# Moving the gather of each stage's first attention tile, and letting the store of one image's tokens be waited for by the next image

## The edit

`Attend` gets a state `first` for the stage it works in, in place of `ahead`: "half" (layer 0's stages, as before), "full" (layer 1 and experts) or "empty" (mamba and attention). A "full" stage finds its first tile gathered in both halves, as every stage in the loop did before, but gathers nothing for the stage behind it. An "empty" stage finds nothing gathered; GpSimd issues the 36 DMAs of its first tile at the start of the stage (`pool_first`), and at its end gathers the whole first tile of the next stage, as before. The number of indirect DMAs stays the same. Mamba and attention spread their places over all but their last 4 of 64 and last 8 of 256 steps. The store at the end of the attention stage signals a semaphore that lives across images; it is waited for by VectorE in the next image's layer 1, ahead of its first write to `tokens`, or behind the loop. So that the loads at the start of layer 1 don't write `tokens` while it is being stored, the heads are loaded to a view of `xT` and transposed from there. The last image's stages are as before.

```diff
     def pool(self, pool, j, place, third):
-        if self.ahead and j == 0 and place < 4:
+        if self.first != "half" and j == 0 and place < 4:
+            return
+        if self.first == "full" and j == self.count - 1 and place >= 4:
             return
...
+    def pool_first(self, pool):
+        if self.count and self.first == "empty":
+            for half in range(2):
+                self.gather(pool, 0, half, 0, self.UNIT)
+
     def pool_ahead(self, pool):
-        if self.count:
+        if self.count and self.first == "empty":
             self.gather(pool, self.count, 1, 0, self.UNIT)
...
 # attend_finish, ahead of the loop
             attend.sync_last(sp)
+            sp.sem_inc(stored, 16 * LOADS)
...
 # attend_end, behind the loop
+        @block.sync
+        def _(sp):
+            sp.wait_ge(stored, 16 * LOADS)
...
 # layer1_phases
+        heads = xT[:].rearrange("p (t c) -> p t c", c=C)
...
-            load_tokens(sp, xt, heads_out, b, S["heads_loaded"])
+            load_tokens(sp, heads, heads_out, b, S["heads_loaded"])
...
-                    ins = nc.tensor.transpose(ring[n % 2][:, t * P:(t + 1) * P], xt[:, 4 * n + t, :], ident[:])
+                    ins = nc.tensor.transpose(ring[n % 2][:, t * P:(t + 1) * P], heads[:, 4 * n + t, :], ident[:])
...
             dve.wait_ge(S["x_loaded"], 16 * LOADS)
+            if stored:
+                dve.wait_ge(stored, 16 * LOADS)
+                dve.sem_inc(stored, -16 * LOADS)
...
 # layer2_mamba
-        first_places, *beside = more.share(2 * T * 3 / 45, *[1] * (2 * T))
+        first_places, *beside = more.share(2 * T * 3 / 45, *[1] * (2 * T - 4), *[0] * 4)
...
+            more.pool_first(pool)
             for place in first_places:
...
 # layer3_attention
-    beside = more.share(*[1] * (NB * T))
+    beside = more.share(*[1] * (NB * T - 8), *[0] * 8)
...
-            store_tokens(sp, out, xt, b, S["stored"])
-            sp.wait_ge(S["stored"], 16 * LOADS)
+            store_tokens(sp, out, xt, b, stored_later or S["stored"])
+            if not stored_later:
+                sp.wait_ge(S["stored"], 16 * LOADS)
...
         def _(pool):
+            more.pool_first(pool)
             for here in beside:
...
 # build
-                places = (attend.tiles((b + 1) * T + sum(BESIDE[:n]), BESIDE[n], fresh=(n == 0)) for n in range(4))
+                places = (attend.tiles((b + 1) * T + sum(BESIDE[:n]), BESIDE[n], fresh=(n == 0), first=("full", "empty")[n % 2])
+                          for n in range(4))
```

More of the change, by code:

```diff
@@ L585, in __init__, with tiles @@
         self.tile, self.count, self.fresh = 0, 0, False
-        self.again, self.ahead = 0, False
-    def tiles(self, tile, count, fresh=False):
-        self.tile, self.count, self.fresh = tile, count, fresh
+        self.again, self.first = 0, "half"
+    def tiles(self, tile, count, fresh=False, first="half"):
+        self.tile, self.count, self.fresh, self.first = tile, count, fresh, first
         return self
@@ L765, in _, with attend_finish @@
                 attend.scalar(act, *place)
-def attend_finish(nc, attend, table):
+def attend_finish(nc, attend, table, stored):
     attend.tiles(T, 0)
-    attend.table, attend.again, attend.ahead = table, 1, True
+    attend.table, attend.again = table, 1
     with nc.Block() as block:
@@ L787, in _, with attend_end @@
             attend.gather(pool, 0, 1, 0, attend.UNIT)
-def attend_end(nc, attend):
+def attend_end(nc, attend, stored):
     with nc.Block() as block:
+        @block.sync
+        def _(sp):
+            sp.wait_ge(stored, 16 * LOADS)
         @block.gpsimd
@@ L818, in layer0_inputs, with layer1_phases @@
     }
-def layer1_phases(nc, x, heads_out, xt, w, b, mark, more):
+def layer1_phases(nc, x, heads_out, xt, w, b, mark, more, stored):
     LEVELS = (3, 5, 7)
@@ L2003, in layer2_experts_inputs, with layer3_attention @@
     }
-def layer3_attention(nc, xt, out, w, b, mark, more):
+def layer3_attention(nc, xt, out, w, b, mark, more, stored_later):
     AHEAD, LATER = 2, 4
-    beside = more.share(*[1] * (NB * T))
+    beside = more.share(*[1] * (NB * T - 8), *[0] * 8)
     with ExitStack() as stack:
@@ L2585, in build @@
                 layer0_prepare(nc, x, weights, records, table[1], b, row0, b + 1, "b", attend.tiles(b * per + start, per))
-            attend_finish(nc, attend, table[1])
+            tokens_stored = signals.enter_context(nc.semaphore("tokens_stored"))
+            attend_finish(nc, attend, table[1], tokens_stored)
             with nc.sbuf_tensor("tokens", [P, T, C], F32) as tokens, nc.Fori(0, B - 1) as b:
-                places = (attend.tiles((b + 1) * T + sum(BESIDE[:n]), BESIDE[n], fresh=(n == 0)) for n in range(4))
-                layer1_phases(nc, x, heads_out, tokens, first_weights, b, "", next(places))
+                places = (attend.tiles((b + 1) * T + sum(BESIDE[:n]), BESIDE[n], fresh=(n == 0), first=("full", "empty")[n % 2])
+                          for n in range(4))
+                layer1_phases(nc, x, heads_out, tokens, first_weights, b, "", next(places), tokens_stored)
                 layer2_mamba(nc, tokens, aps["l2a"] | tables, "", next(places))
                 layer2_experts(nc, tokens, aps["l2f"] | tables, "", next(places))
-                layer3_attention(nc, tokens, tokens_out, tables, b, "", next(places))
-            attend_end(nc, attend)
+                layer3_attention(nc, tokens, tokens_out, tables, b, "", next(places), tokens_stored)
+            attend_end(nc, attend, tokens_stored)
         alone = attend.tiles(0, 0)
         with nc.sbuf_tensor("last_tokens", [P, T, C], F32) as tokens:
-            layer1_phases(nc, x, heads_out, tokens, first_weights, B - 1, "z", alone)
+            layer1_phases(nc, x, heads_out, tokens, first_weights, B - 1, "z", alone, None)
             layer2_mamba(nc, tokens, aps["l2a"] | tables, "z", alone)
             layer2_experts(nc, tokens, aps["l2f"] | tables, "z", alone)
-            layer3_attention(nc, tokens, tokens_out, tables, B - 1, "z", alone)
+            layer3_attention(nc, tokens, tokens_out, tables, B - 1, "z", alone, None)
         layer3_experts(nc, tokens_out, out, scratch("chosen", (B, EX, N)), aps["l3f"] | tables)
```

## What the kernel has to compute

```python
# layer 0: deformable attention (the "heads"), all four images
x = x + L0(gn(x))          # offsets and masks from a convolution, a bilinear gather of keys and values
                           # at 36 points a token (4 groups x 9 taps, 4 cells each), softmax over the taps,
                           # weighted sum, then a projection (w_proj, b_proj)
# layer 1: focal modulation convolution
x = x + L1(gn(x))
# layer 2: two-way state-space model (mamba), then a top-2 mixture of 8 experts
t = t + mamba(ln(t))
t = t + experts(ln(t))
# layer 3: attention of all tokens with all, then an expert layer that chooses tokens
s = ln(t)
t = t + softmax(s @ s.T) @ s
t = t + L3_experts(ln(t))
```

## The kernel as it stood

| | |
|---|---|
| median of 3 runs | 9420.39 us (9415.83 to 9422.3) |
| the profiled execution, its time | 9425.85 us |
| the profiled execution, its span | 9424.0 us |
| mean granted TensorE clock | 0.861 of full speed |
| TensorE busy | 7288.2 us, 77% |
| VectorE busy | 5633.4 us, 60% |
| GpSimd busy | 5013.5 us, 53% |
| ScalarE busy | 3124.6 us, 33% |
| indirect DMAs issued by GpSimd (line 641) | 4644, 4478.1 us busy, mean 964 ns |

### Its profile

One profiled execution on the slowest core, in us unless ns is written; L12 is line 12 of the kernel. 1 busy time (PEld: TensorE's weight loads), 2 busy tenths in 40 slices (PEclk: granted clock), 3 DMA queues, 4 the chain that ended last, 5 costly groups with the idle time before them and its releaser, 6 DMA issues. The chain is left out here.

```text
span 9424.0 us, 92407 instructions
## 1 busy us (share of the span) xinstructions
PE 7288.2 (77%) x25600; PEld 3847.5 (41%) x25600; DVE 5633.4 (60%) x10172; ACT 3124.6 (33%) x9060; POOL 5013.5 (53%) x5182
## 2 busy tenths in 40 slices
PE   8182828269697698777967978699679798989966
PEld 3031313124464343335643433366434345654434
DVE  3366666556798755667987556689865304552053
ACT  3121212111354243214533432155234204544431
POOL 0577777767576576775766767667667301210000
PEclk9595969679798899888978989799789898989977
DMA  0436363543222234432222344312223410000026
GB/s 27 144 105 178 104 178 103 162 137 127 75 75 77 79 110 127 137 114 69 77 73 88 111 128 142 109 61 78 80 88 111 89 43 13 1 3 1 1 54 206
DMA packets 568768, 868.12 MB, mean 92 GB/s; under 512 B 231360, under 2 KB 392232, under 8 KB 564656
## 3 DMA queue, kind: packets, MB, share of 16 engines
q0 software_dynamic: 223776, 611.36, 21.2%
q1 hardware_dynamic: 344464, 250.60, 9.1%
HBM read 775.68 MB, written 85.93 MB: 91 GB/s over the span
## 5 line engine op out<-in xcount | busy, mean ns | idle before, releaser
L641 POOL DMA_INDIRECT att_got<-table,att_rec x4644 | 4478.1, 964 | 2164.9 <-issue 1294.2
L709 DVE TENSOR_REDUCE att_raw<-att_prod 128x64 f32<-128x2304 f32 x256 | 1049.8, 4101 | 26.9
L682 DVE TENSOR_TENSOR att_prod<-att_got,att_ps 128x2304 f32<-128x2304 f32 x256 | 653.4, 2552 | 602.6 <-DMA att_got<-table,att_rec 575.8
L993 PE MATMUL l_ring<-l_img,l_taps 128*128 128x512 f32 (+2 forms) x2160 | 808.9, 610 | 106.9 <-DMA l_taps<-in_l_phase_taps_dram 102.6
L2055 PE MATMUL l3a_ps_s<-l3a_xT 128*128 128x512 f32 x1536 | 790.7, 597 | 26.5 <-PEq L2054 26.5
L2068 PE MATMUL l3a_ps_o<-l3a_E,l3a_xn 128*128 128x512 f32 x1536 | 785.1, 593 | 0.0
L2103 ACT ACTIVATE l3a_E<-l3a_ps_s,l3a_shift 128x512 f32<-128x512 f32 x768 | 527.4, 687 | 600.9 <-ACTq L2102 600.5
L703 DVE TENSOR_TENSOR att_prod<-att_got,att_ps 128x2304 f32<-128x2304 f32 x256 | 653.7, 2554 | 25.3 <-DVE att_ps L698 3.3
L685 DVE TENSOR_REDUCE att_dots<-att_prod 128x72 f32<-128x2304 f32 x256 | 652.9, 2550 | 6.8
L729 ACT ACTIVATE att_prob<-att_logit,att_top 128x9 f32<-128x9 f32 x512 | 149.8, 295 | 1313.8 <-ACTq L726 1312.0
L993 PEld LDWEIGHTS l_ring<-l_img,l_taps 128*128 128x128 f32 (+2 forms) x2160 | 337.4, 191 | 578.7 <-issue 445.9
(11 more groups left out here) (785 smaller groups left out, 13292.0 us busy)
## 6 DMA issues: line engine op xcount, KB each, us to landing
att_got<-table,att_rec POOLq DMA_INDIRECT x4662
l3m_w<-in_l3f_weight_dram SPq DMA_DIRECT2D x32, 1024.0 KB, 7.9
table<-l0b_xt SPq DMA_DIRECT2D x96, 256.0 KB, 5.3
att_rec<-records SPq DMA_DIRECT2D x129, 154.0 KB, 2.3
l_taps<-in_l_phase_taps_dram SPq DMA_DIRECT2D x12, 1344.0 KB, 6.2
records<-l0b_rec SPq DMA_DIRECT2D x12, 1232.0 KB, 13.2
l_taps<-in_l_phase_taps_dram SPq DMA_DIRECT2D x12, 960.0 KB, 5.3
table<-l0a_xt SPq DMA_DIRECT2D x32, 256.0 KB, 3.9
```

The lines of the kernel that those rows point to most:

```text
L641: pool.indirect_dma_start(self.got[half][:, at, :], None, self.table, bass.IndirectOffsetOnAxis(ap=self.rec[k][:, row:row + 1].bitcast(U32 ...
L682: nc.vector.tensor_tensor(by_group, keys, q.unsqueeze(2).to_broadcast([P, 2, 4 * K2, HC]), ALU.mult).then_inc(self.scored, 1)
L709: nc.vector.tensor_reduce(raw, by_group.rearrange("p g n f -> p g f n"), AX.X, ALU.add).then_inc(self.weighted, 1)
L993: return nc.tensor.matmul(banks[half][:], taps[m % 2][part, block_row * k + i, :], img[level % 2][part, g, y:y + HALF, xx:xx + W], start=s ...
```

## Forecast, written ahead of the run

Bound by stage ends, where a barrier holds every engine until GpSimd has issued its last gather. 42 + 2 - 2 = 42 us an image, 126 us for three rounds, gives 9420 - 126 = 9294 us, range 9262 to 9325 us.

## Measured

Faster: a run takes 1.7% less time than it did.

| | before | after |
|---|---|---|
| median of 4 runs each | 9420.9 us (9415.8 to 9422.3) | 9267.0 us (9256.8 to 9282.8) |
| ratio, 95% interval | | 0.9834 [0.9822, 0.9846] |
| span of the profiled execution | 9424.0 us | 9281.0 us |
| mean granted TensorE clock | 0.861 | 0.868 |
| GpSimd busy | 5013.5 us | 5026.7 us |

A forecast was written before the change was run, and what follows sets the result against it.

The forecast's parts named there:

- Layer 1 and experts: Ends of both stages: without the moved gathers they end with VectorE, saving 25.6 us and 16.6 us an image.
- The 36 gathers at the head of mamba and attention: Setup of both stages: 45 us of GpSimd that otherwise waits there, counted as nothing.
- 2 us of gain: Mamba's end: about 2 us gained, as its last gathers come a little ahead of VectorE's closing additions.
- a stall of 8 us: Attention: softmax places come earlier, gathered data don't; ScalarE and TensorE stall some 8 us, the store is issued later.
- 0 to 3 us lost: Border behind attention: net loss of 0 to 3 us, as the stall delays the store; 2 us in the sum.
- The store that isn't waited for: Border behind attention: dropping the wait gives little, as GpSimd still ends where it did and the store comes later.
- without its wait that would be some 5 us earlier: Border behind attention: without the wait for the store, the next stage would start some 5 us earlier.
- The strongest way to a slower kernel: In mamba, 60 steps 0.5 us slower each, attention stalled by 20 us: over 45 us an image, 9435 us; slower 0.015.

## Review

### Why the prediction held, and where its terms were off

The forecast was 9294 us, from 42 us an image in the loop; measured were 9267 us. The main cause of the outcome is the one it named: GpSimd's gathers for the next stage's first tile no longer hold the barrier at the end of layer 1 and of experts. With only the gathers moved, and the store and the places as before, the kernel took 9284.0 us against 9420.6 us, 137 of the 154 us. Most of the other 17 us comes from the four last steps of mamba, which are free now of places, the pieces of the next image's gathering attention that run between a stage's own steps: they give 9.3 us an image, against which experts take 2.3 us more and attention loses 2.4 us by its own light last steps. The gain was 48.9 us an image, 6.9 more than forecast, and 5.8 of these 6.9 are mamba's; the measured time lies near the lower end of the range of 9262 to 9325 us. Point by point:

- Layer 1 and experts were forecast at 25.6 and 16.6 us an image, since they would end with VectorE instead of GpSimd. They do, and gave 26.7 and 17.4 us (27.9 and 19.6 us with only the gathers moved). The ends themselves gave 3.3 us more each: the next stage starts 0.64 us behind VectorE's last row, where it had started 3.9 us behind GpSimd's last gather, and the forecast carried the 3.9 us over. On the other side VectorE's last addition came 2.2 us later in layer 1 and 2.4 us later in experts than before. The Trainium skill, in Perfetto Trace Analysis, section DMA Instruction — SWDGE (GPSIMD), states that the profiler ends such an instruction when the last DSP has generated its descriptors, not when the data has moved. The trace agrees: the packets of the last gather of layer 1 go on for 1.5 us behind its row, and GpSimd's closing wait of the block ends 3.3 us behind it. What fills the rest of these 3.3 us, no run shows.
- The 36 gathers at the head of mamba and attention were counted as free, since GpSimd waits in their setup. They nearly are: with only the gathers moved, mamba is 1.5 us longer (4.6 in one round) and attention 1.3 us, and mamba's 1.5 us lie at its end, where experts start 9.6 us behind the last gather instead of 6.6.
- Mamba was forecast at 2 us of gain, as its last gathers would come ahead of VectorE's closing additions. It gained 7.8 us, and for another reason. With its places spread over all 64 steps again it took 591.2 us instead of 581.9: the four last steps without places are worth 9.3 us. In them GpSimd gets done with its places, so it starts the 18 gathers that close the stage at 547.3 us instead of 557.1 and ends them 9.2 us sooner, and VectorE's last addition comes 5.5 us sooner. The last gather's row does now end 1.4 us ahead of VectorE, but the stage still ends with GpSimd, 9.6 us behind that row. The forecast had looked only at whether one place a step would slow the other 60; with them GpSimd's 61st of 64 products for mamba starts 523.8 us into the stage instead of 522.4, 1.4 us later in all. This is the term that was most mis-sized.
- In attention the forecast saw a stall of 8 us, as softmax places come before their data, a store that is issued that much later, and 0 to 3 us lost. VectorE's last addition ended 490.68 us into the stage, and 487.04 us with the places over all steps again: a stall of 3.6 us. The stage lost 3.0 us, the edge of what was forecast. GpSimd's last gather comes where it did (495.6 us into the stage against 495.3), as was forecast, but the late store falls on it: its packets go on for 4 to 5 us behind its row, against 1.4 us with no store, and without the store the stage is 2.9 us shorter.
- The store that isn't waited for was forecast to bring nothing once that stall is paid, and some 5 us an image by itself. By itself it brought nothing: 9420.4 us against 9420.6. SyncE's waits of 5.1 and 1.9 us became 7.2 us at the barrier. The step "without its wait that would be some 5 us earlier" failed: GpSimd comes last there, 1.7 us behind SyncE with its wait for the bytes, and at this border 10 us pass behind GpSimd's last gather even with the store left out.

The strongest way to a slower kernel, GpSimd setting a slower pace for 60 of mamba's steps by 0.5 us each, didn't come about: they cost 1.4 us in all, and the stage got shorter.

### What to carry to other kernels

Where stages end in a barrier, look at which engine does its last instruction there; prefetch for the next stage belongs where that engine waits anyway, as in the next stage's setup, not behind the last work of all others. A wait that is seen to end last on one queue may only hide another engine's: look at what stands at the barrier without it before a saving is put down. And side work that is spread evenly over a stage's steps should stop a few steps before the end if its own tail would otherwise run behind them, as in mamba, where that gained 9.3 us. It is no rule for every stage: in attention, where GpSimd's last gather came at the same time either way, light last steps cost 2.4 us.

### What the runs showed of the hardware that was not expected

- The same kind of barrier costs very different times behind GpSimd. In us behind the end of the last gather's row, first round of the loop:

| end of | kernel | its last packet | barrier opens | next stage's first load |
|---|---|---|---|---|
| layer 1 | before | 1.5 | 3.3 | 3.9 |
| mamba | before | 1.5 | 6.0 | 6.6 |
| mamba | after | 1.5 | 8.9 | 9.6 |
| attention | before | 2.5 | 4.4 | 9.2 |
| attention | after | 5.0 | 8.4 | 13.5 |
| attention | after, its places over all steps | 2.1 | 6.0 | 10.0 |
| attention | after, store left out | 1.4 | 6.0 | 10.1 |

- In each of these GpSimd's closing wait ends as the barrier opens, so the time up to there is GpSimd's. Experts behave as layer 1 does before the change, and where VectorE is last the first load comes 0.64 us behind it. What makes GpSimd's wait 3.3, 6.0 or 8.9 us long stays open. Behind mamba it is 6.0 us in the two kernels with the gathers as before and 8.9 us in all that moved them, within 0.1 us each time, with the same 18 gathers at that end.
- From the barrier to the next first load it takes 0.55 to 0.95 us at the other borders, but 3.9 to 5.1 us behind attention, where the hardware loop jumps back. In the kernel before, the engines branch between 3744.3 and 3744.8 us and the first load is issued at 3748.45; six instruction packets (q14, q8) of 57 KB together are moved between 3745.3 and 3747.9 us. All runs show such packets in this gap. That the engines wait for them is likely, but no run changed them to show it.
- Single executions wander, and layer 1 most: 486.9 to 490.6 us in the three rounds of the profiled execution after, 484.1 to 492.2 us with attention's places over all steps, 515.6 to 520.5 us with only the store deferred. This isn't owed to the change: 13 runs of the kernel before lie 29 us apart, 4 runs of the kernel after 26 us, 4 with only the gathers moved 5 us. The granted clock of TensorE goes with it (0.86 in the stage of 484.1 us, 0.83 in that of 520.5), but which of the two follows the other isn't shown.
- Experts took 208.7 us on average behind mamba's light last steps and 206.4 without them. Why stays open.
